# Global attention's maxima: transposed rows moved into the last PSUM bank, and an earlier copy of the V sum out of PSUM

## The chip, the cores and the metric

One Trainium2 chip, all 8 of its cores, one program launched once. The metric is the device time in microseconds (us) of the slowest core; a kernel's time is the median of its runs. Every core is assigned one of two roles. In this kernel four cores (0, 2, 4 and 6) have the role called LOW and run for about 1850 to 1864 us; the other four (1, 3, 5 and 7, role HIGH) are done after about 580 us. So the LOW cores set the time, and the page and the rows below are of core 4 unless another core is named.

## The reference, cut to what matters

The input x is 2 images of 384 channels and 96 x 96 pixels. After a group norm, half of the heads attend within windows of 2 x 2 pixels (HIGH cores). The other six heads (LOW cores) attend globally: every one of the 9216 pixels of an image is a query, the 2304 means over 2 x 2 pixels are the keys and values.

```python
q = (x.reshape(B, N, C) @ Wl_q).reshape(B, N, L_HEADS, HEAD_DIM).transpose(0, 2, 1, 3)
xp = x.reshape(Bx, Hx // WS, WS, Wx // WS, WS, C).mean(axis=(2, 4))
kv = (xp.reshape(Bx, M, C) @ Wl_kv).reshape(Bx, M, 2, L_HEADS, HEAD_DIM)
...
attn = jnp.einsum('bhnd,bhmd->bhnm', q, k) * SCALE
attn = jax.nn.softmax(attn, axis=-1)
out = jnp.einsum('bhnm,bhmd->bhnd', attn, v)
```

Both halves are projected, added to x, normed again, and a 5 x 5 depthwise convolution of displaced channels is added. The change touches the global attention alone.

## The kernel before, in words

A LOW core first makes q, k and v of its image and stores them (`low_projections`), then runs `global_attention` for all six heads, then the output projection and the convolution for its own 96 channels. `global_attention` is the stage from about 224 to 1700 us of the trace.

Tiles. A tile is one head and 1536 queries: 6 heads x 6 chunks = 36 tiles. Keys are worked on in 18 blocks of 128 lanes, two blocks making a pair, so a tile has 9 pairs. For a pair, TensorE makes 6 score units (`scores`, L1025): 128 keys x 512 queries into one of three `score_ps` banks, with two more rows of the contraction that subtract each query's maximum. ScalarE takes each unit through the exponential into `probs` (`exp`, L1087), a ring of 14 key blocks in SBUF. TensorE multiplies the probabilities with V into `out_ps` (`weigh`, L1036: 16 matmuls a pair), two pairs behind the scores: the last two pairs of a tile are weighed in pairs 0 and 1 of the next tile.

Sums. The sum over the keys is made elsewhere: GpSimd (POOL) issues a DMA that adds the second block of a pair onto the first (`join`, L1129, 768 KB) once TensorE has weighed the pair, and two joins later adds the result onto `prob_sum` (`add`, L1144). After a tile's last add, TensorE folds `prob_sum` over the lanes with a matrix of ones (`fold`, L1048) in pair 5 of the next tile, behind that pair's `weigh`. ScalarE copies the fold out (`move_sum`, L1102), VectorE inverts it (L1178, L1182, L1189 with ScalarE's L1107), and POOL multiplies it with the V sum (`divide`, L1152). The V sum itself leaves `out_ps` by ScalarE's `move_out` (L1094), placed in ScalarE's queue behind the exponential of unit `MOVE_OUT_AFTER` = 9 of the next tile. TensorE's `weigh(t, 0)`, in pair 2, waits for it, since it overwrites `out_ps`.

Maxima. Each query's maximum over the keys is needed before its tile's scores. TensorE makes the products a second time with the queries on the lanes (`max_unit`, L1012) into four banks `max_ps`, VectorE reduces them (`read_unit`, L1204). A tile has 45 such units in 9 periods of 5: four units of one bank (512 columns) and a wide one of two banks (1024 columns). The places of a period are bank 2, bank 3, banks 0 and 1 (wide), bank 2, bank 3. A unit waits until VectorE has read the unit that was last in its place. A tile's last unit lies in bank 3, and the next tile's second unit is the next one there. The units run about a tile and a half ahead: in a steady tile, the units of a later tile end with pair 3, and those of the tile after it begin with pair 4.

After a tile's last unit VectorE runs `split_max`: one reduction of the parts (L1209), a transposition of 32 x 32 blocks `tile_max` to `max_rows` (L1211, 128 x 32, both in SBUF), and a rounding of the scaled maxima to an f16 part (L1216, TENSOR_SCALAR) and an f16 remainder (L1218, SCALAR_TENSOR_TENSOR, which reads `max_rows` and the first part). Its end, `m_ready`, releases the DMAs that bring the maxima into the query ring (L953, L958). VectorE's queue is in order: the next tile's units are read only behind `split_max`.

Order of TensorE within a pair (written out by hand, `MAX_AT` = {0: 1, 2: 2, 4: 1, 5: 1}): `weigh`, the fold in pair 5, then score 0, max 0, scores 1 and 2, max 1, max 2 (two matmuls), scores 3 and 4, max 3, score 5, max 4 (one matmul, or two of 256 columns). A score unit n waits until ScalarE has drained unit n - 3. In the text below S is the start of a pair's score 0. In the first 27 pairs three extra periods of max units are spread, so that in these some pairs have two.

The DMA queue of SP loads q for tiles ahead, and k and v of the next head (four DMAs, 720 KB in all) in tiles 1, 7, 13, 19 and 25.

Of the kernel before, what the change touches and what calls it, by code (L numbers as in the profile page):

```python
# [782 lines left out]
def global_attention(nc, roles, q_dram, k_dram, v_dram, m_dram, att_dram, att_early):  # L783
# [11 lines left out]
    ALU, ACT, AX = mybir.AluOpType, mybir.ActivationFunctionType, mybir.AxisListType  # L795
# [25 lines left out]
    PERIOD = 5  # L821
# [10 lines left out]
    PV_LAG = 2  # L832
    FOLD_PAIR = 5
    FOLD_UNIT = PER_PAIR * FOLD_PAIR
    MOVE_OUT_AFTER, SPREAD_AFTER = 9, 44
    TURN_AT, BACK_AT = 6, 7
    DIVIDE_PAIR = 6
    JOIN_LEAD = 2
# [2 lines left out]
    with ExitStack() as ctx:  # L841
        def sb(name, shape, dt=f32):
            return ctx.enter_context(nc.sbuf_tensor(name, shape, dt))

        def sem(name):
            return ctx.enter_context(nc.semaphore(name))
# [7 lines left out]
        prob_sum = sb("prob_sum", [LANES, 2, QT])  # L854
        part_max = sb("part_max", [LANES, QB, PIECES + 1])
        tile_max = sb("tile_max", [LANES, 32])
        max_rows = sb("max_rows", [LANES, 32])
        max_split = sb("max_split", [LANES, 2, 32], f16)
        out_sb = sb("out_sb", [LANES, 2, QUARTER])
        sum_sb = sb("sum_sb", [LANES, QUARTER])  # L860
# [4 lines left out]
        score_ps = ctx.enter_context(nc.psum_tensor("score_ps", [LANES, SCORE_BANKS, BANK], f32))  # L865
        max_ps = ctx.enter_context(nc.psum_tensor("max_ps", [LANES, MAX_BANKS, BANK], f32))
        out_ps = ctx.enter_context(nc.psum_tensor("out_ps", [LANES, BANK], f32))

        q_in, kv_in, m_in, m_saved = sem("q_in"), sem("kv_in"), sem("m_in"), sem("m_saved")
        consts_set, filled, drained, pv_done = sem("consts_set"), sem("score_filled"), sem("score_drained"), sem("pv_done")  # L870
        paired = [sem(f"paired{i}") for i in range(3)]
        adds_done, out_moved, spread_done = sem("adds_done"), sem("out_moved"), sem("spread_done")
        inv_step, early_in, part_set = sem("inv_step"), sem("early_in"), sem("part_set")
        maxqk_done, max_read, m_ready = sem("maxqk_done"), sem("max_read"), sem("m_ready")
        o_ready, o_saved, dve_step = sem("o_ready"), sem("o_saved"), sem("dve_step")
        block = ctx.enter_context(nc.Block())
# [29 lines left out]
            i = g % PERIOD  # L906
            return (0, 2) if i == WIDE_AT else (2 + (i - (i > WIDE_AT)) % 2, 1)

        def max_freed(g):

            i = g % PERIOD
            back = (2, 2, PERIOD, 3, 3)[i]
            return g - back + 1

        def max_units(t, pair):

# [75 lines left out]
        @block.tensor  # L992
        def _(pe):
            def max_unit(g):
                t = g // MAXU
                if g % MAXU == 0:

                    pe.wait_ge(q_in, 48 * (t + 1))
                    pe.wait_ge(kv_in, 64 * (t // CHUNKS + 1))
                if max_freed(g) > 0:  # L1000

                    pe.wait_ge(max_read, max_freed(g))
                first_qb, which, piece = max_unit_of(g)
                bank, banks = max_place(g)
                if piece == "rest":
                    qb = first_qb + 2 * which - 2
                    parts = [(qb + i, PIECES * BANK, bank, i * REST, REST) for i in range(2)]
                else:
                    qb, at, count = piece
                    parts = [(first_qb + qb, (at + i) * BANK, bank + i, 0, BANK) for i in range(count)]  # L1010
                for qb, key, b, to, n in parts:
                    last = nc.tensor.matmul(max_ps[:, b, to:to + n], q_ring[0:3 * D, t % SLOTS, qb * LANES:(qb + 1) * LANES],  # L1012
                                            k_ring[0:3 * D, t // CHUNKS % 2, key:key + n], start=True, stop=True)
                last.then_inc(maxqk_done, 1)

            def scores(t, u):
                n = unit_turn(t, u)
                if u == 0:

                    pe.wait_ge(m_in, 16 * (t + 1))  # L1020
                if n >= SCORE_BANKS:

                    pe.wait_ge(drained, n - SCORE_BANKS + 1)
                kb, at = u // PER_KB, u % PER_KB * BANK
                nc.tensor.matmul(score_ps[:, n % SCORE_BANKS, :], k_ring[0:3 * D + 2, t // CHUNKS % 2, kb * LANES:(kb + 1) * LANES],  # L1025
                                 q_ring[0:3 * D + 2, t % SLOTS, at:at + BANK], start=True, stop=True).then_inc(filled, 1)

            def weigh(t, pair):

                pe.wait_ge(drained, exps_for(t, pair))  # L1030
                if pair == 0 and t > 0:

                    pe.wait_ge(out_moved, t)
                for kb in (2 * pair, 2 * pair + 1):
                    for quarter in range(4):
                        last = nc.tensor.matmul(out_ps[quarter * D:(quarter + 1) * D, 0:QUARTER], v_ring[:, t // CHUNKS % 2, kb * D:(kb + 1) * D],  # L1036
                                                slot(t, kb)[:, quarter * QUARTER:(quarter + 1) * QUARTER], start=kb == 0, stop=kb == KB - 1)
                last.then_inc(pv_done, 1)

            def fold(t):  # L1040
                n = fold_turn(t)

                pe.wait_ge(adds_done, (PAIRS - 1) * t + pairs_added(t) - 1)
                pe.wait_ge(drained, n - SCORE_BANKS + 1)
                parts = [prob_sum[:, t % 2, :]] + [slot(t, kb) for kb in range(2 * pairs_added(t), KB)]
                for i, part in enumerate(parts):
                    for quarter in range(4):
                        last = nc.tensor.matmul(score_ps[quarter * D:(quarter + 1) * D, n % SCORE_BANKS, 0:QUARTER], ones[:, :],  # L1048
                                                part[:, quarter * QUARTER:(quarter + 1) * QUARTER], start=i == 0, stop=i == len(parts) - 1)
                last.then_inc(filled, 1)  # L1050

            with pe.If(roles["tensor"] == LOW):
                for g in range(MAX_FIRST):
                    max_unit(g)

                pe.wait_ge(consts_set, 3)
                for t in range(TILES):
                    for pair in range(PAIRS):
                        due = list(max_units(t, pair))
                        doubled = len(due) > PERIOD  # L1060
                        if pair >= PV_LAG:
                            weigh(t, pair - PV_LAG)
                        elif t > 0:
                            weigh(t - 1, PAIRS + pair - PV_LAG)
                        if t > 0 and pair == FOLD_PAIR:
                            fold(t - 1)
                        for i in range(PER_PAIR):
                            scores(t, PER_PAIR * pair + i)
                            for _ in range(MAX_AT.get(i, 0) + (doubled and i < PERIOD)):
                                if due:  # L1070
                                    max_unit(due.pop(0))
                for pair in range(PAIRS - PV_LAG, PAIRS):
                    weigh(TILES - 1, pair)
                fold(TILES - 1)
# [96 lines left out]
        def _(dve):  # L1171
# [19 lines left out]
            def read_unit(g):  # L1191
                dve.wait_ge(maxqk_done, g + 1)
                if g % MAXU == 0:

                    dve.wait_ge(dve_step, SMALL * (g // MAXU) + 1)
                first_qb, which, piece = max_unit_of(g)
                bank, banks = max_place(g)
                if piece == "rest":
                    qb = first_qb + 2 * which - 2
                    out, src = part_max[:, qb:qb + 2, PIECES], max_ps[:, bank, :].rearrange("p (c k) -> p c k", k=REST)  # L1200
                else:
                    qb, at, count = piece
                    out, src = part_max[:, first_qb + qb, at:at + 1], max_ps[:, bank:bank + banks, :].rearrange("p b k -> p (b k)")
                nc.vector.tensor_reduce(out, src, AX.X, ALU.max).then_inc(max_read, 1)  # L1204

            def split_max(t):

                dve.wait_ge(max_read, MAXU * (t + 1))
                nc.vector.tensor_reduce(tile_max[:, 0:QB], part_max[:, :, :], AX.X, ALU.max).then_inc(dve_step, 1)  # L1209
                dve.wait_ge(dve_step, SMALL * t + 2)  # L1210
                nc.vector.transpose(max_rows[:, :], tile_max[:, :]).then_inc(dve_step, 1)  # L1211
                dve.wait_ge(dve_step, SMALL * t + 3)
                if t > 0:

                    dve.wait_ge(m_saved, 64 * t)
                nc.vector.tensor_scalar(max_split[:, 0, :], max_rows[:, :], -1.0 / STEP, None, ALU.mult).then_inc(dve_step, 1)  # L1216
                dve.wait_ge(dve_step, SMALL * t + 4)
                nc.vector.scalar_tensor_tensor(max_split[:, 1, :], max_rows[:, :], -1.0 / STEP, max_split[:, 0, :],  # L1218
                                               ALU.mult, ALU.subtract).then_inc(m_ready, 1)
# [439 lines left out]
```

## Time and profile before

| | us |
|---|---|
| median of 3 runs | 1863.71 |
| lowest, highest | 1860.02, 1914.21 |
| the profiled execution, its own time | 1865.27 |
| its span from first to last instruction (core 4, the slowest) | 1863.5 |
| spans of cores 0, 2, 6 | 1851.2, 1852.4, 1856.1 |
| spans of cores 1, 3, 5, 7 | 579.4, 581.1, 579.0, 582.7 |

The span leaves out 1.8 us of the profiled execution's own time, and that time is 1.6 us over the median. Starts in the rows are in us from the start of the span; PE is TensorE's matmuls, PEld its weight loads, which run beside matmuls; DVE is VectorE, ACT is ScalarE. In a timeline a row holds a start, a duration, an engine, a line, an operation and the tiles that it writes and reads; rows of like instructions are merged (x5), and square brackets hold the idle time before the first of them with what ended it. A row of the table of stretches holds the stretch, its length, the busy us (and instructions) of PE, PEld, DVE, ACT and POOL, the granted clock of TensorE as a part of its full 2.4 GHz, the mean busy share of the 16 DMA engines, and GB/s.

### The profile page before, as it was taken

The page shows a single profiled execution, that of the slowest core. Times are in us where ns is not written, and L with a number is a line of the kernel's source. Part 1 is how long each engine was busy: PE and PEld are TensorE (multiplying, and loading weights), DVE is VectorE, ACT ScalarE, POOL GpSimd, SP SyncE. Part 2 cuts the span into 40 slices and gives each one's busy share as a digit, 9 for nine tenths or more (in the row PEclk, how much of TensorE's full clock was granted, in tenths as well). Part 3 has the DMA queues.
Part 4 walks back from the last instruction along what each step waited for, and adds up shares of the span by engine and source line. Part 5 has one row for each costly group of instructions (what it writes and reads, how often), then busy time and mean ns, then how long its engine had stood idle before and what let it go on. Part 6 is the DMA issues. An engine that isn't in the chain of part 4 may idle for free. (4 is left out here: it accounts for less than half of the span.)

```text
span 1863.5 us, 28465 instructions; the slowest of 8 cores (579.0 to 1863.5 us)
## 1 busy us (share of the span) xinstructions
PE 1620.4 (87%) x10762; PEld 641.3 (34%) x10762; DVE 1545.7 (83%) x2195; ACT 1152.4 (62%) x2196; POOL 1398.7 (75%) x678
## 2 busy tenths in 40 slices
PE   0288679999999999999999999999999999998567
PEld 0155413333333333333333333333333333332147
DVE  8777598988998998988999899999899999880194
ACT  1244306667776777766777776777676777776452
POOL 2244204789988999988899988999898899889540
PEclk9989858999999999999999999999999999998778
DMA  9554306889999999999999999999999999999597
GB/s 298 203 165 141 105 13 119 176 166 195 194 194 198 190 189 190 196 194 196 185 191 187 197 201 193 193 191 187 197 195 193 188 194 184 203 204 193 113 236 153
DMA packets 110314, 339.98 MB, mean 182 GB/s; under 512 B 48602, under 2 KB 55546, under 8 KB 108922
## 3 DMA queue, kind: packets, MB, share of 16 engines
q0 software_dynamic: 46224, 252.47, 69.5%
q1 hardware_dynamic: 63722, 84.74, 15.8%
q8 instruction: 87, 1.43, 0.3%
q10 hardware_dynamic: 224, 0.88, 0.1%
q14 instruction: 57, 0.47, 0.1%
HBM read 59.72 MB, written 25.88 MB: 46 GB/s over the span
## 5 line engine op out<-in xcount | busy, mean ns | idle before, releaser
L1204 DVE TENSOR_REDUCE part_max<-max_ps 128x1 f32<-128x512 f32 (+2 forms) x1620 | 1184.4, 790 | 144.3 <-PE max_ps L1012 142.7
L1087 ACT ACTIVATE probs<-score_ps 128x512 f32<-128x512 f32 x1944 | 1001.1, 604 | 407.8 <-PE score_ps L1025 404.4
L1144 POOL TENSOR_TENSOR prob_sum<-prob_sum,probs 128x1536 f32<-128x1536 f32 x249 | 1007.8, 4047 | 5.8 <-DMA probs<-probs 5.5
L1012 PE MATMUL max_ps<-k_ring,q_ring 96*128 96x512 f16 (+1 forms) x2160 | 651.2, 369 | 70.6 <-DVE part_max L1204 59.9
L1025 PE MATMUL score_ps<-q_ring,k_ring 98*128 98x512 f16 x1944 | 645.0, 385 | 6.4 <-ACT probs L1087 3.4
L1129 POOL DMA_DIRECT2D probs<-probs x321 | 418.4, 1311 | 205.4 <-PE out_ps L1036 186.3
L1036 PE MATMUL out_ps<-probs,v_ring 128*32 128x384 f32 x5184 | 495.5, 501 | 10.8 <-ACT out_sb L1094 10.8
L1025 PEld LDWEIGHTS score_ps<-q_ring,k_ring 98*128 98x128 f16 x1944 | 187.7, 97 | 490.2 <-ACT probs L1087 314.1
L1012 PEld LDWEIGHTS max_ps<-k_ring,q_ring 96*128 96x128 f16 x2160 | 211.2, 98 | 276.4 <-DVE part_max L1204 113.0
L1036 PEld LDWEIGHTS out_ps<-probs,v_ring 128*32 128x32 f32 x5184 | 139.7, 110 | 225.0 <-issue 153.1
L1144 POOL TENSOR_TENSOR prob_sum<-probs 128x1536 f32<-128x1536 f32 x36 | 133.4, 3705 | 13.0 <-issue 12.7
L715 POOL TENSOR_TENSOR lxl<-lxn,lxh 128x1536 f16<-128x1536 f32 x18 | 58.0, 3237 | 80.2 <-ACT lxh L691 80.2
L648 PE MATMUL lring_ps<-lxh,wh 128*96 128x512 f16 x108 | 46.6, 431 | 39.7 <-issue 21.4
L1102 ACT ACTIVATE sum_sb<-score_ps 128x384 f32<-128x384 f32 x36 | 17.7, 491 | 83.3 <-PE score_ps L1048 83.3
L1152 POOL TENSOR_TENSOR o_norm<-out_sb,recip 128x384 f32<-128x384 f32 x36 | 57.2, 1588 | 9.3 <-DVE recip L1189 9.3
L1178 DVE STREAM_TRANSPOSE sum_t<-sum_sb 128x384 f32<-128x384 f32 x36 | 20.5, 570 | 50.4 <-ACT sum_sb L1102 50.4
L1216 DVE TENSOR_SCALAR max_split<-max_rows 128x32 f16<-128x32 f32 x36 | 57.3, 1593 | 1.4 <-DVE max_rows L1211 0.2
L246 PE MATMUL g_ps<-mean_sq,to_g 128*32 128x2 f32 x6 | 0.5, 192 | 58.2 <-DVE mean_sq L201 58.2
L648 PE MATMUL lring_ps<-lxl,wh 128*96 128x512 f16 x108 | 46.0, 426 | 0.0
L648 PE MATMUL lring_ps<-lxh,wl 128*96 128x512 f16 x108 | 45.4, 420 | 0.0
L691 ACT CAST lxh<-lxn 128x1536 f16<-128x1536 f32 x18 | 26.3, 1468 | 28.5 <-DVE lxn L264 28.5
L264 DVE TENSOR_SCALAR lxn<-x_ring,mean_rstd 128x768 f32<-128x768 f32 x36 | 39.2, 1135 | 5.3 <-PEq L291 5.3
(139 smaller groups left out, 794.6 us busy)
## 6 DMA issues: line engine op xcount, KB each, us to landing
probs<-probs POOLq DMA_DIRECT2D x321, 768.0 KB, 7.9
pieces<-x SPq DMA_DIRECT2D x9, 1536.0 KB, 22.0
x_ring<-x SPq DMA_DIRECT2D x18, 768.0 KB, 7.6
q_ring<-q_parts SPq DMA_DIRECT2D x108, 96.0 KB, 6.4
q_parts<-q_st SPq DMA_DIRECT2D x24, 288.0 KB, 2.8
attention_out<-o_norm SPq DMA_DIRECT2D x36, 192.0 KB
att_late<-attention_out SPq DMA_DIRECT2D x4, 1152.0 KB, 19.4
xb<-x_mine SPq DMA_DIRECT2D x6, 576.0 KB, 21.9
```

The costliest lines, as they stand in the source:

```text
L264: last = nc.vector.tensor_scalar(dst[:, dy], src[:, dy], mean_rstd[:, ct, 0:1], mean_rstd[:, ct, 1:2], ALU.subtract, ALU.mult)
L648: last = nc.tensor.matmul(ring_ps[0:M, bank, 0:width], (wh, wl)[a][:, ct, col + mt * M:col + (mt + 1) * M], moving, start=m == 0, stop=m = ...
L715: nc.gpsimd.tensor_tensor(xl[:, s % 2, ct, :], xn[:, ct, :], xh[:, s % 2, ct, :], ALU.subtract).then_inc(xl_done, 1)
L1012: last = nc.tensor.matmul(max_ps[:, b, to:to + n], q_ring[0:3 * D, t % SLOTS, qb * LANES:(qb + 1) * LANES], k_ring[0:3 * D, t // CHUNKS % ...
L1025: nc.tensor.matmul(score_ps[:, n % SCORE_BANKS, :], k_ring[0:3 * D + 2, t // CHUNKS % 2, kb * LANES:(kb + 1) * LANES], q_ring[0:3 * D + 2, ...
L1036: last = nc.tensor.matmul(out_ps[quarter * D:(quarter + 1) * D, 0:QUARTER], v_ring[:, t // CHUNKS % 2, kb * D:(kb + 1) * D], slot(t, kb)[: ...
L1087: nc.scalar.activation(probs[:, kb % RING, at:at + BANK], score_ps[:, n % SCORE_BANKS, :], ACT.Exp, scale=SCALE).then_inc(drained, 1)
L1129: pool.dma_start(slot(t, 2 * pair), slot(t, 2 * pair + 1), accum_op=ALU.add).then_inc(paired[turn % 3], 16)
L1144: nc.gpsimd.tensor_tensor(whole, first, slot(t, 2 * pair), ALU.add).then_inc(adds_done, 1)
L1152: nc.gpsimd.tensor_tensor(o_norm[:, :], out_sb[:, t % 2, :], recip[:, :], ALU.mult).then_inc(o_ready, 1)
L1204: nc.vector.tensor_reduce(out, src, AX.X, ALU.max).then_inc(max_read, 1)
L1216: nc.vector.tensor_scalar(max_split[:, 0, :], max_rows[:, :], -1.0 / STEP, None, ALU.mult).then_inc(dve_step, 1)
```

## The change

1. `max_rows` is no longer a tensor in SBUF but the first 32 columns of `max_ps` bank 3, the bank that held the tile's last unit. The transposition L1211 now writes PSUM, and L1216 and L1218 read `max_rows` from PSUM.
2. TensorE must not overwrite the bank before it is read: where the unit that was last in a place ended a tile, the next unit there now waits for `m_ready` (the end of L1218) and not for that unit's own reduction. This concerns the second unit of each tile.
3. The bookkeeping follows: the reductions of a tile's last unit count a semaphore of their own (`last_read`), all others `max_read`, and `split_max` waits for both. All other waits of `max_unit` name the same events as before.
4. `MOVE_OUT_AFTER` goes from 9 to 6: ScalarE copies the V sum out behind the exponential of the first score unit of pair 1 (the tile's seventh), not behind its fourth.

```diff
-    MOVE_OUT_AFTER, SPREAD_AFTER = 9, 44
+    MOVE_OUT_AFTER, SPREAD_AFTER = 6, 44
...
-        max_rows = sb("max_rows", [LANES, 32])
...
+        max_rows = max_ps[:, MAX_BANKS - 1, 0:32]
...
+        last_read = sem("last_read")
...
-        def max_freed(g):
-
-            i = g % PERIOD
-            back = (2, 2, PERIOD, 3, 3)[i]
-            return g - back + 1
+        def last_in_slot(g):
+
+            return g - (2, 2, PERIOD, 3, 3)[g % PERIOD]
+
+        def reads_through(g):
+
+            return g + 1 - (g + 1) // MAXU
+
+        def ends_tile(g):
+            return g % MAXU == MAXU - 1
...
-                if max_freed(g) > 0:
-
-                    pe.wait_ge(max_read, max_freed(g))
+                old = last_in_slot(g)
+                if old >= 0 and ends_tile(old):
+                    pe.wait_ge(m_ready, old // MAXU + 1)
+                elif old >= 0:
+
+                    pe.wait_ge(max_read, reads_through(old))
...
-                nc.vector.tensor_reduce(out, src, AX.X, ALU.max).then_inc(max_read, 1)
+                nc.vector.tensor_reduce(out, src, AX.X, ALU.max).then_inc(last_read if ends_tile(g) else max_read, 1)
...
-                dve.wait_ge(max_read, MAXU * (t + 1))
+                dve.wait_ge(max_read, (MAXU - 1) * (t + 1))
+                dve.wait_ge(last_read, t + 1)
```

## Rows read from the trace of the kernel before

**Rows 1.** Table of stretches: three tiles, split to split.

```profile
394.20:432.60 38.40, 38.10 (x267) 14.10 (x266) 34.71 (x53) 28.58 (x57) 34.92 (x19) 1.00 0.93 186
432.60:472.30 39.70, 38.32 (x267) 14.03 (x266) 36.05 (x52) 28.68 (x57) 36.36 (x19) 1.00 0.96 192
...
591.50:634.10 42.60, 40.07 (x268) 14.39 (x267) 37.24 (x53) 28.68 (x57) 37.55 (x19) 0.96 0.96 194
```

**Rows 2.** Who waited for whom, 350 to 1700 us: total, times, longest.

```profile
PE max_ps L1012 <- DVE part_max L1204: 43.1, 32, 3.6
...
PE score_ps L1048 <- POOL prob_sum L1144: 4.2, 3, 2.6
```

**Rows 3.** Instructions on max_split, whole span: ns shortest/median/longest, starts.

```profile
L1216 DVE TENSOR_SCALAR max_split<-max_rows x36: 181/1623/4062, 266.5 to 1678.8; 128x32 f16<-128x32 f32 x36
L1218 DVE SCALAR_TENSOR_TENSOR max_split<-max_rows,max_split x36: 191/192/4156, 266.8 to 1680.3; 128x32 f16<-128x32 f32 x36
```

**Rows 4.** The page's costliest groups: busy us, mean ns, idle before.

```profile
L1216 DVE TENSOR_SCALAR max_split<-max_rows 128x32 f16<-128x32 f32 x36 | 57.3, 1593 | 1.4 <-DVE max_rows L1211 0.2
```

**Rows 5.** Timeline of DVE and POOL: an early split and a regular one.

```profile
307.56 4.03 DVE L1218 SCALAR_TENSOR_TENSOR max_split<-max_rows,max_split 128x32 f16<-128x32 f32 x1
...
711.65 3.95 POOL L1144 TENSOR_TENSOR prob_sum<-prob_sum,probs 128x1536 f32<-128x1536 f32 x1
...
713.53 0.22 DVE L1209 TENSOR_REDUCE tile_max<-part_max 128x12 f32<-128x60 f32 x1
...
714.03 1.63 DVE L1216 TENSOR_SCALAR max_split<-max_rows 128x32 f16<-128x32 f32 x1
```

**Rows 6.** Timeline of PE: first scores of three pairs, and a wait.

```profile
709.18 0.39 PE L1025 MATMUL score_ps<-q_ring,k_ring 98*128 98x512 f16 x1
...
713.32 0.39 PE L1025 MATMUL score_ps<-q_ring,k_ring 98*128 98x512 f16 x1
...
716.54 0.39 PE L1012 MATMUL max_ps<-k_ring,q_ring 96*128 96x512 f16 x1 [1.10 <-DVE part_max L1204]
...
719.53 0.39 PE L1025 MATMUL score_ps<-q_ring,k_ring 98*128 98x512 f16 x1
```

**Rows 7.** Timeline of the one steady split whose L1216 was short.

```profile
394.02 0.39 PE L1025 MATMUL score_ps<-q_ring,k_ring 98*128 98x512 f16 x1
...
394.73 0.26 DVE L1216 TENSOR_SCALAR max_split<-max_rows 128x32 f16<-128x32 f32 x1
394.90 0.81 PE L1012 MATMUL max_ps<-k_ring,q_ring 96*128 96x512 f16 x3
...
398.87 0.39 PE L1025 MATMUL score_ps<-q_ring,k_ring 98*128 98x512 f16 x1
```

**Rows 8.** VectorE operations with an operand in PSUM or SBUF beside a busy POOL.

```profile
L264 DVE TENSOR_SCALAR lxn<-x_ring,mean_rstd x36: 667/672/3459, 70.7 to 192.5; 128x768 f32<-128x768 f32 x36
...
L762 DVE SCALAR_TENSOR_TENSOR q_st<-lring_ps,q_st x36: 674/686/689, 89.5 to 214.9; 96x512 f16<-96x512 f32 x36
```

**Rows 9.** Groups by shape: reductions from PSUM, 350 to 1700 us: busy us, mean ns.

```profile
L1204 DVE TENSOR_REDUCE part_max<-max_ps 128x1 f32<-128x512 f32 x990 | 654.9, 684 | 126.6 <-PE max_ps L1012 126.5
L1204 DVE TENSOR_REDUCE part_max<-max_ps 128x1 f32<-128x1024 f32 x297 | 360.8, 1215 | 0.6 <-PE max_ps L1012 0.6
```

**Rows 10.** Timeline of pair 1 of a tile: the copy out of the V sum.

```profile
702.15 0.10 PEld L1025 LDWEIGHTS score_ps<-q_ring,k_ring 98*128 98x128 f16 x1 [0.21 <-ACT probs L1087]
...
702.97 0.50 ACT L1094 ACTIVATE out_sb<-out_ps 128x384 f32<-128x384 f32 x1
703.34 1.10 ACT L1087 ACTIVATE probs<-score_ps 128x512 f32<-128x512 f32 x2
...
703.61 1.50 PE L1036 MATMUL out_ps<-probs,v_ring 128*32 128x384 f32 x16 [0.30 <-ACT out_sb L1094]
```

**Rows 11.** Core 0, timeline of POOL: adds around one load of k and v.

```profile
837.17 3.44 POOL L1144 TENSOR_TENSOR prob_sum<-probs 128x1536 f32<-128x1536 f32 x1 [3.36 <-issue]
...
875.17 3.45 POOL L1144 TENSOR_TENSOR prob_sum<-probs 128x1536 f32<-128x1536 f32 x1 [1.71 <-issue]
```

## The prediction

> **What bounds the kernel now.** I read the spans of the cores first: the four LOW cores are alone for two thirds of the time, and some 1400 us of it is the global attention, 36 tiles one after another. So the question is what one tile costs. The table of stretches, cut from split to split [rows 1], shows a regular tile of 39.7 us in which TensorE is busy 38.3, VectorE 36.1, POOL 36.4, at full clock, with the DMA engines busy for 0.96 of it. Four things are nearly full; which one ends last must be read inside the tile. The list of waits [rows 2] gives the answer: matmuls waited 43.1 us in 32 stalls, about one a tile, for VectorE's reading of the maxima. For POOL's last add they waited 4.2 us in all.
>
> The undisturbed pair takes 4.14 us (709.18 to 713.32) [rows 6], and here TensorE streams without a gap. The pair in which the split falls takes 6.21 (713.32 to 719.53) [rows 6]. The fold's 8 matmuls are 0.64 of it (a weighing's 16 take 1.50, 0.22 of it the tail of the last, the rest 0.08 each [rows 10]), so the stall is 6.21 - 4.14 - 0.64 = 1.43 us. Its cause is one instruction. L1216 rounds 32 columns in 181 ns when it is free, but has a median of 1623 ns and reaches 4062; L1218, likewise 191 ns, twice took over 4 us [rows 3, 5]. The regular L1216 starts at 714.03 and ends at 715.66, just behind POOL's add (711.65 + 3.95 = 715.60) [rows 5]. So VectorE waits for POOL's add to end, and the next tile's units wait behind it. Once, at 394.73, no such wait came: L1216 took 0.26, the pair 4.85 (394.02 to 398.87) [rows 7], and the tile 38.4 instead of 39.7 [rows 1]. One us of this wait costs one us of tile.
>
> **Part 1: max_rows in PSUM.** Does the wait go? Rows speak for it. A TENSOR_SCALAR with both operands in SBUF (L264) ranges from 667 to 3459 ns; a SCALAR_TENSOR_TENSOR of the same stage with one operand in PSUM and one in SBUF (L762) stays within 674 to 689 in 36 of 36 [rows 8]. The 1287 reductions from PSUM mean 684 and 1215 ns under a POOL that is nearly always adding [rows 9]. After the change L1216 reads PSUM, and L1218 PSUM and one SBUF tile, as L762. I therefore take 0.19 us for each; the other end, a wait that stays, is a rival.
>
> The Trainium skill states the mechanism (SBUF — State Buffer, Who interferes with whom): a VectorE instruction with at most one SBUF input, outside the 2-port modes, does not contend with GpSimd, while tensor_scalar between SBUF tiles may enter such a mode; by that rule, too, both waits vanish.
>
> What is removed: L1216 is 57.3 us over 36 [rows 4], less 36 x 0.18 = 6.5, gives 50.8. The two long L1218 give 4.03 + 4.16 - 0.38 = 7.8 [rows 3, 5]. Together 58.6 us, all on the path by the tile of 394.
>
> Is an access to PSUM dearer? 1024 columns take 1215 ns and 512 take 684, so 512 columns are 531 and the fixed part is 153 [rows 9]. The reduction of 60 columns from SBUF took 0.22 [rows 5], which is 62 plus 154 to 158. No difference; I take the transposition, L1216 and L1218 as they are (0.21, 0.18, 0.19). Bounds: from nothing to 0.1 us for each of the three, 0 to 11 us over 36 tiles. The Trainium skill speaks against this (VectorE: DVE Perf Modes, The TRN2 errata): its table has 120 cycles fixed for PSUM to SBUF against 58 for SBUF to SBUF. By an estimate from that table the two reads would add 0.13 us a tile, some 5 us in all; the rows above show no such step, and the sum goes without it.
>
> **Part 2: the new wait.** The next tile's second unit now waits for m_ready. TensorE wants it at S + 0.88 (394.90 - 394.02) [rows 7]. L1216 starts at S + 0.71 [rows 5 to 7]. With 0.19 for it, 0.19 for L1218 and 0.03 between, m_ready comes at S + 1.12; the release of a waiting matmul takes about 0.1 (the old stall ended at 716.54 [rows 6]: L1216's end at 715.66, 0.2 for L1218, 0.6 for reading the first unit, and that), so it starts at S + 1.22: 0.34 late. Queued behind it are the wide unit, scores 3 to 5 and the next weighing, and behind those the exponentials, so this is on the path. The old stall at max 3 (1.10 us in [rows 6]) is then gone: the first unit is read from S + 1.03 to 1.67, max 3 is due only at S + 2.3. The tile of 394 already contains 0.06 of stall (4.85 - 4.14 - 0.64), so the price is 0.28 a tile, 35 x 0.28 = 9.8 us. Bounds: 0 (if the release is seen sooner and the order absorbs it) to 0.5, that is 0 to 18. The separate semaphore adds no instruction on an engine's datapath, one wait of VectorE on itself: nothing.
>
> **Part 3: the earlier copy.** Now the copy (702.97) delays the next exponential to 703.34, 0.37 us, and TensorE's weighing waits 0.30 for it [rows 10]. Behind the first exponential, out_moved comes 1.5 us sooner and this 0.30 goes. But the exponentials of units 7 and 8 then come 0.37 later, and scores 10 and 11 need their banks: score 10's weight load already starts only when ScalarE lets it, at 702.15 [rows 10], with about 0.12 us before its matmul is due. So 0.25 to 0.31 us is lost there. I take 0 for this edit; bounds -0.1 to +0.1 a tile, -4 to +4 us. The cover of the copy is gone, one stall replaces another. No DMA moves with it, and ScalarE, busy 28.7 of 39.7 us [rows 1], has 1.2 us idle a pair to catch up in.
>
> **What is late next.** A regular tile becomes 38.37 + 0.28 = 38.6 us. POOL needs 38.00 us from one tile's first add to the next's when it never waits for TensorE (837.17 to 875.17 on core 0, of which 1.71 is a wait for a DMA) [rows 11]. DMA engines busy 0.96 of 39.7 are busy 38.1. Both fit, barely. They don't where k and v are loaded, in five tiles: there a join landed late and POOL idled 3.36 us [rows 11]. Before, the split's stall often hid that; now the fold waits for the add. I take 1.3 us for each, between 0 and the 3.36: +6.5 us. On the other side, long stalls also lowered the clock (42.6 us at a granted 0.96 [rows 1], where VectorE was busy only 1.2 us more, of the extra 2.9); there are three such tiles, and I credit 5 us, bounds 0 to 6.
>
> **Sum.** -58.6 + 9.8 + 0 + 6.5 - 5 = -47.3 us. From the profiled execution's 1865.3: 1818.0; it lies 1.6 over the median, so 1816.4 against 1863.7. The slowest core may be another then, a few us either way. I take 1817, 2.5% less. Faster or slower by 2% (37 us) is about what a measurement of this kernel can tell from no change. The cover of terms gives the case's own range: 1806 to 1828.
>
> **Rivals.**
> (a) The DMA engines become the bound. For: 0.96 busy [rows 1], and every join counts. Against: the tile of 394 ran in 38.4 us at 0.93. If they can't do better than they do now, regular tiles stay near 39.2 to 39.7, and only the long stalls and part of the rest are saved, about 20 us: 1845. Chance 0.12.
> (b) POOL's chain (join lands, add, join) is late by so much around the five loads that folds wait in the following tiles too. For: the 38.00 us of [rows 11] leave only 0.6 us a tile to recover in. Against: folds have waited for POOL three times only [rows 2]. Half a us over 30 tiles lost: 1832. Chance 0.12.
> (c) The change doesn't do what it says: the rounding still waits for POOL's add, whatever its source. Then TensorE stands at the second unit and not at max 3. m_ready stays at S + 2.56 (L1216 ends at 715.66, L1218 0.2 later); the unit starts at S + 2.66 in place of S + 0.88, 1.78 late against 1.43 now, 0.35 worse, 13 us over 36: 1877. It decides on the side of slower as soon as the chain from S + 0.71 to m_ready is longer than 1.5 us. Against it stand [rows 8, 9]. Chance 0.06.
> (d) The copy out is dearer than thought: if scores 10 and 11 lost the whole 0.37 and the next exponentials too, 0.4 a tile, 14 us: 1831. Chance 0.05.
>
> **Chances.** The forecast has 0.65. Faster by over 2% means under 1826.4: nearly all of the forecast's part and a quarter of (b) and (d), 0.66. Within 2%: the rest of these and (a) and (c), 0.31; beyond +2% only what I haven't seen, 0.03. The range for 8 in 10 takes in (b), (d) and the bounds: 1806 to 1838.
>
> **What would show it.** Right: L1216 and L1218 near 190 ns in all 36, none above 300; PE's wait for part_max L1204 down from 43 us to a few, and in its place about 0.3 us a tile at L1012 released by L1218; regular splits 38.6 us apart; the wait of out_ps for out_sb gone and a small one of score_ps for probs in its place; DMA share 0.98 or more. Wrong: L1216 still in steps of POOL's adds (c), tiles above 39 with joins landing later than before (a), waits of L1048 for POOL well above 4 us (b).

## The result, and the profile after

The changed kernel takes 1817.2 us against 1862.1 for the kernel before, measured beside it, a ratio of 0.976 (95% interval 0.973 to 0.979); a second measurement (change_again) gave 0.974 (0.970 to 0.977). The prediction was 1817, or 47 us less; measured were 45 and, in the second, 52 us (1820.1 against 1872.2). Here and below medians are of all runs, while ratios and their intervals leave out the runs in which the cores of one die were over 1% longer at a lower clock. The profiled execution took 1817.95 us; its slowest core is now core 0, with a span of 1816.2. All rows "after" are of core 0.

The lines named below moved down by 9 or 10: maxima units are L1021, scores L1034, weighing L1045, fold L1057, copy out L1103, reductions L1213, the split L1219 to L1228, adds L1153. Instructions on max_split over the whole span (ns shortest/median/longest):

```profile
L1226 DVE TENSOR_SCALAR max_split<-max_ps x36: 191/192/192, 267.4 to 1633.0; 128x32 f16<-128x32 f32 x36
L1228 DVE SCALAR_TENSOR_TENSOR max_split<-max_ps,max_split x36: 190/191/192, 267.6 to 1633.2; 128x32 f16<-128x32 f32 x36
```

Against [rows 3] both are at their shortest in all 36 tiles: 57.3 us of rounding [rows 4] are 6.9 now. The timeline of a regular split and of the next pair's first score, DVE and PE:

```profile
427.03 0.39 PE L1034 MATMUL score_ps<-q_ring,k_ring 98*128 98x512 f16 x1
...
427.31 0.22 DVE L1219 TENSOR_REDUCE tile_max<-part_max 128x12 f32<-128x60 f32 x1
...
427.56 0.23 DVE L1221 STREAM_TRANSPOSE max_ps<-tile_max 128x32 f32<-128x32 f32 x1
427.82 0.19 DVE L1226 TENSOR_SCALAR max_split<-max_ps 128x32 f16<-128x32 f32 x1
428.05 0.19 DVE L1228 SCALAR_TENSOR_TENSOR max_split<-max_ps,max_split 128x32 f16<-128x32 f32 x1
...
428.30 0.82 PE L1021 MATMUL max_ps<-k_ring,q_ring 96*128 96x512 f16 x3 [0.22 <-DVE max_split L1228]
...
432.21 0.39 PE L1034 MATMUL score_ps<-q_ring,k_ring 98*128 98x512 f16 x1
```

The pair of the split takes 5.18 us (427.03 to 432.21) and took 6.21 [rows 6]. The wait at max 3 is gone, and the new one stands at the second unit: it starts at S + 1.27, not at S + 0.88, 0.39 us late. The square bracket says 0.22, since it counts from when the matmul before it ended; the delay of the stream is read from start to start. The reduction that opens the split starts at S + 0.28, and started at S + 0.21 in the kernel before (713.53 against 713.32) [rows 5, 6]: the part on why the prediction was right comes back to this. The pair with the copy out:

```profile
414.28 0.39 PE L1034 MATMUL score_ps<-q_ring,k_ring 98*128 98x512 f16 x1
...
415.26 0.49 ACT L1103 ACTIVATE out_sb<-out_ps 128x384 f32<-128x384 f32 x1
...
415.63 2.57 ACT L1096 ACTIVATE probs<-score_ps 128x512 f32<-128x512 f32 x5
...
416.29 0.10 PEld L1034 LDWEIGHTS score_ps<-q_ring,k_ring 98*128 98x128 f16 x1 [0.60 <-ACT probs L1096]
...
416.78 0.10 PEld L1034 LDWEIGHTS score_ps<-q_ring,k_ring 98*128 98x128 f16 x1 [0.38 <-ACT probs L1096]
...
418.75 0.39 PE L1034 MATMUL score_ps<-q_ring,k_ring 98*128 98x512 f16 x1
```

Here the weighing waits no longer [rows 10], but scores 10 and 11 do, longer than the 0.21 and 0.27 that their loads always wait: the pair takes 4.47 us, 0.33 over 4.14. Three stretches of the changed kernel (same columns as [rows 1]): a regular tile, the last full one, and a tile after a load of k and v:

```profile
504.60:543.30 38.70, 38.38 (x268) 13.87 (x267) 34.67 (x53) 28.69 (x57) 36.45 (x19) 1.00 1.00 200
1590.20:1632.40 42.20, 38.94 (x268) 13.59 (x267) 34.83 (x52) 28.70 (x57) 35.84 (x19) 1.00 0.96 200
853.40:893.10 39.70, 38.55 (x268) 13.73 (x267) 34.66 (x53) 28.69 (x57) 37.78 (x21) 1.00 1.00 200
```

Regular tiles are 38.65 us apart (39.73 before). TensorE is busy as before, VectorE 1.4 us less, and the DMA engines went from 0.96 to 1.00 of a shorter tile. A join now takes a median of 8.5 us from issue to landing, and took 8.0 before. The list of waits, 340 to 1660 us:

```profile
POOL probs L1138 <- PE out_ps L1045: 30.8, 24, 4.3
...
PE max_ps L1021 <- DVE max_split L1228: 6.9, 31, 0.2
...
PE score_ps L1057 <- POOL prob_sum L1153: 5.7, 6, 2.6
...
PE score_ps L1034 <- ACT probs L1096: 3.0, 6, 1.4
...
PE max_ps L1021 <- DVE part_max L1213: 1.3, 1, 1.3
```

43.1 us of waiting for VectorE's reductions [rows 2] are 1.3, with 6.9 at the new place. Core 0's thirty tiles from the fifth split to the 35th went from 1200.5 to 1162.9 us. By cores, the spans of 0, 2, 4 and 6 fell by 35, 48, 51 and 44 us: ahead of those tiles the two splits with a wait of 4 us are gone everywhere, but core 0 had a first tile of 41.4 us against 37.6 (see the last section), and behind them some was given back. The metric fell from core 4's time before to core 0's after.

### The profile page after: what moved, and what is told of

It reads as the page before. It is cut to its first block and busy times, and to the rows that moved or that the text cites. A ratio compares the mean times of both kernels' runs of the same rounds, so it can differ in the third digit from the quotient of the medians.

```text
span 1816.2 us, 28501 instructions; the slowest of 8 cores (577.2 to 1816.2 us)
## 1 busy us (share of the span) xinstructions
PE 1613.6 (89%) x10762; PEld 632.8 (35%) x10762; DVE 1485.6 (82%) x2195; ACT 1151.7 (63%) x2196; POOL 1393.5 (77%) x678
## 5 line engine op out<-in xcount | busy, mean ns | idle before, releaser
L1213 DVE TENSOR_REDUCE part_max<-max_ps 128x1 f32<-128x512 f32 (+2 forms) x1620 | 1184.9, 790 | 151.2 <-PE max_ps L1021 149.4
L1153 POOL TENSOR_TENSOR prob_sum<-prob_sum,probs 128x1536 f32<-128x1536 f32 x249 | 1008.2, 4049 | 6.3 <-DMA probs<-probs 6.0
L1021 PE MATMUL max_ps<-k_ring,q_ring 96*128 96x512 f16 (+1 forms) x2160 | 650.6, 369 | 33.3 <-DVE part_max L1213 14.9
L1034 PE MATMUL score_ps<-q_ring,k_ring 98*128 98x512 f16 x1944 | 650.0, 385 | 11.8 <-ACT probs L1096 5.7
L1138 POOL DMA_DIRECT2D probs<-probs x321 | 424.3, 1337 | 125.1 <-PE out_ps L1045 111.3
L1045 PE MATMUL out_ps<-probs,v_ring 128*32 128x384 f32 x5184 | 489.8, 496 | 0.0
L1034 PEld LDWEIGHTS score_ps<-q_ring,k_ring 98*128 98x128 f16 x1944 | 187.6, 97 | 507.7 <-ACT probs L1096 328.7
L1021 PEld LDWEIGHTS max_ps<-k_ring,q_ring 96*128 96x128 f16 x2160 | 209.1, 99 | 224.9 <-DVE part_max L1213 37.9
L1045 PEld LDWEIGHTS out_ps<-probs,v_ring 128*32 128x32 f32 x5184 | 136.1, 109 | 218.2 <-issue 144.8
L1153 POOL TENSOR_TENSOR prob_sum<-probs 128x1536 f32<-128x1536 f32 x36 | 125.0, 3473 | 49.2 <-issue 49.1
L1161 POOL TENSOR_TENSOR o_norm<-out_sb,recip 128x384 f32<-128x384 f32 x36 | 58.6, 1628 | 9.3 <-DVE recip L1198 9.3
L762 DVE SCALAR_TENSOR_TENSOR q_st<-lring_ps,q_st 96x512 f16<-96x512 f32 x36 | 24.5, 682 | 21.0 <-ACT q_st L677 21.0
```

Of the source, the lines that this page charges most:

```text
L1138: pool.dma_start(slot(t, 2 * pair), slot(t, 2 * pair + 1), accum_op=ALU.add).then_inc(paired[turn % 3], 16)
L1153: nc.gpsimd.tensor_tensor(whole, first, slot(t, 2 * pair), ALU.add).then_inc(adds_done, 1)
L1161: nc.gpsimd.tensor_tensor(o_norm[:, :], out_sb[:, t % 2, :], recip[:, :], ALU.mult).then_inc(o_ready, 1)
L1213: nc.vector.tensor_reduce(out, src, AX.X, ALU.max).then_inc(last_read if ends_tile(g) else max_read, 1)
```

## The experiments

All are compared with the kernel before, measured beside them.

**Each part alone.** rows_only is the change with

```diff
-    MOVE_OUT_AFTER, SPREAD_AFTER = 6, 44
+    MOVE_OUT_AFTER, SPREAD_AFTER = 9, 44
```

> Only the transposed maxima in PSUM; the copy out of the V sum stays behind the tenth unit. Theory (all of the gain is VectorE's freed rounding): regular tiles 38.7 us apart (38.65 with both parts, plus 0.37 - 0.33 for the other copy stall), 47 to 20 us less than before in all, ratio 0.976 like the whole change. Rival (the earlier copy carries part of the gain): regular tiles 39.0 or more and a ratio above 0.98.

Measured: 0.974 (0.972 to 0.976), regular tiles 38.70 us. copy6_only is the kernel before with that line the other way round.

> Only the earlier copy out of the V sum, on the kernel before. Theory (one stall replaces another): regular tiles 39.69 instead of 39.73 us, the pair with the copy 4.47 instead of 4.51, total 1 to 2 us less, ratio 0.999. Rival (the weighing's wait was worth its whole 0.30 to 0.37 us): regular tiles 39.4, 12 us less, ratio 0.993.

Measured: 0.9997 (0.9987 to 1.0007), regular tiles 39.7 as before. On core 0 the pair with the copy takes 4.47 us (median), as expected, but the split's pair 6.23 and not 6.19: VectorE's wait for POOL's add takes the 0.04 back. So the transposed maxima carry the whole gain. The earlier copy is worth 0.05 us a tile in the changed kernel and nothing that shows in the time.

**Does an operation with two SBUF inputs wait?** remainder_sbuf keeps everything and lets only the remainder read SBUF again:

```diff
                 nc.vector.transpose(max_rows[:, :], tile_max[:, :]).then_inc(dve_step, 1)
+                nc.vector.transpose(rows_sb[:, :], tile_max[:, :]).then_inc(rows_set, 1)
...
-                nc.vector.scalar_tensor_tensor(max_split[:, 1, :], max_rows[:, :], -1.0 / STEP, max_split[:, 0, :],
+                nc.vector.scalar_tensor_tensor(max_split[:, 1, :], rows_sb[:, :], -1.0 / STEP, max_split[:, 0, :],
```

> The whole change, but the rows are transposed a second time, into SBUF, and the remainder (the SCALAR_TENSOR_TENSOR) reads them there, so it has two SBUF inputs again; the rounding still reads PSUM. Theory (an operation with two SBUF inputs waits for POOL's add like the old rounding): the rounding stays at 0.19, the remainder takes about 1.2 to 1.4 us in regular tiles, and since TensorE now stands at the second unit, regular tiles are 39.7 + 0.3 = 40.0 us, total 1865 to 1880, not faster than before. Rival (only the rounding's form waits, the remainder waits only when an add begins between the two): remainder 0.19, tiles 38.65 + 0.25 for the added transposition = 38.9, ratio 0.981.

Measured: 1.006 (1.004 to 1.008), 1874.8 us, regular tiles 39.8. The timeline of its core 0 around a regular split:

```profile
512.69 4.15 POOL L1154 TENSOR_TENSOR prob_sum<-prob_sum,probs 128x1536 f32<-128x1536 f32 x1
...
514.51 0.39 PE L1035 MATMUL score_ps<-q_ring,k_ring 98*128 98x512 f16 x1
...
515.44 0.19 DVE L1229 TENSOR_SCALAR max_split<-max_ps 128x32 f16<-128x32 f32 x1
515.66 1.23 DVE L1231 SCALAR_TENSOR_TENSOR max_split<-rows_sb,max_split 128x32 f16<-128x32 f32 x1
...
516.95 0.82 PE L1022 MATMUL max_ps<-k_ring,q_ring 96*128 96x512 f16 x3 [1.40 <-DVE max_split L1231]
...
520.87 0.39 PE L1035 MATMUL score_ps<-q_ring,k_ring 98*128 98x512 f16 x1
```

The rounding from PSUM stays at 0.19 while POOL adds (512.69 to 516.84); the remainder, started at 515.66, ends at 516.89, 0.05 us behind the add. Moving one operand of 32 columns from PSUM to SBUF gives back the whole gain and more. The Trainium skill states it so (SBUF — State Buffer, Who interferes with whom): a VectorE instruction with two SBUF inputs contends with a GpSimd instruction that reads SBUF; the trace agrees, 1.23 us against 0.19. The second transposition is not the cause: it puts the rounding 0.14 us later (S + 0.93 against S + 0.79), and the wait for the end of the add covers that. The old rounding had one SBUF input only; for that form the change itself is the test, with 0.19 us in 36 of 36. This is also rival (c) made real: the pair takes 6.36 us, 0.15 more than before and not 0.35, since it is the last operation that waits and not the last but one. The total expected was right, the 40.0 us for a tile too high by 0.2.

**What the new wait costs.** wide_bank puts the rows into the wide unit's second bank, where only that unit's second matmul must wait:

```diff
-        max_rows = max_ps[:, MAX_BANKS - 1, 0:32]
+        max_rows = max_ps[:, 1, 0:32]
...
-                    pe.wait_ge(m_ready, old // MAXU + 1)
+                    pe.wait_ge(last_read, old // MAXU + 1)
...
                 for qb, key, b, to, n in parts:
+                    if b == 1 and g >= MAXU and g % MAXU == WIDE_AT:
+                        pe.wait_ge(m_ready, g // MAXU)
```

> The whole change, with the transposed maxima in the wide unit's second bank, so that only that unit's second matmul waits for m_ready, due at S + 1.31 us against a release at S + 1.2. Theory (the wait at the second unit costs 0.40 us a tile): the split's pair takes 4.14 + 0.64 + 0 to 0.06 us, regular tiles 38.3 us, total 10 to 13 us under the change's, ratio to before near 0.970. Rival (the stall only moves, to the reading of the first units or to a DMA bound): regular tiles stay at 38.6, ratio 0.976.

Measured: 0.973 (0.972 to 0.975), 1813.2 us. Regular tiles are 38.33 us, 0.32 less, as the first theory has it: in its timeline the second and third units start at S + 0.88 (501.99 against 501.11), and 0.08 us remain at the pair's last unit.

```profile
501.11 0.39 PE L1036 MATMUL score_ps<-q_ring,k_ring 98*128 98x512 f16 x1
...
501.99 0.81 PE L1023 MATMUL max_ps<-k_ring,q_ring 96*128 96x512 f16 x3
...
505.97 0.39 PE L1036 MATMUL score_ps<-q_ring,k_ring 98*128 98x512 f16 x1
```

But the total is not 10 to 13 us lower. Against rows_only, measured beside it (1813.6), nothing. Core 0's thirty tiles take 1159.0 us, 3.9 less than in the change and not 9.6.

**What the copy costs.** copy8 is the change with MOVE_OUT_AFTER = 8.

> The whole change, with the copy behind the ninth unit (MOVE_OUT_AFTER = 8). Theory (the copy costs what it delays: units 8 and 9 are needed early by scores 11 and 12, unit 10 only by the next pair): neither scores 10 and 11 nor the weighing wait, the pair with the copy takes 4.14 to 4.20 us, regular tiles 38.3 to 38.4 us, total 8 to 11 us under the change's, ratio to before near 0.971. Rival (DMA engines, at a share of 1.00 in a tile of 38.65 us, are the bound already): regular tiles stay at 38.6, ratio 0.976.

Measured: 0.974 (0.972 to 0.976), 1813.6 us. The pair with the copy takes 4.14 us, tiles 38.33; again the tile is as expected, and the total is not. Part of what was gained in regular tiles went in the others: the two tiles after core 0's third load take 38.93 and 39.86 us in copy8 and 39.08 and 39.69 in the change, 2.13 us over two regular tiles of 38.33 against 1.47 over two of 38.65. Core 0's thirty tiles are 5.5 us shorter than in the change, not 30 x 0.32 = 9.6. Its last full one is 2.1 longer, but that tile differs as much between two executions of the changed kernel (42.20 us on core 0 here, 43.58 in change_again). The rest is hidden because only the slowest core counts: averaged over the four LOW cores and the runs behind the ratio, the spans are 1810.1 us in rows_only, 1807.6 in copy8 and 1807.1 in wide_bank. So both edits do make the cores 2.5 to 3.0 us faster, less than the total can tell.

**Where it goes.** wide_bank_copy8 has both edits.

> Both improvements at once: maxima in the wide unit's second bank, copy behind the ninth unit. Theory (TensorE's own stream of 37.90 us is the shortest tile, but POOL's chain of 38.0 us and the joins' DMAs stand just beside it): undisturbed tiles 38.0 us, and what they gain is mostly given back around the loads of k and v; total 2 to 6 us under either alone, ratio to before 0.970 to 0.973. Rival (no other bound yet): 0.32 us on each of 33 tiles more, 10 us under either alone, ratio 0.968. Rival (DMA bound at the 38.65 us x 1.00 of the changed kernel, 38.3 reached): tiles stay at 38.3 and the ratio at 0.974.

Measured: 0.972 (0.969 to 0.975), 1812.9 us; its best regular tiles take 38.00, others 38.1 to 38.7. It is the fastest point value of a complete kernel, but its interval overlaps with that of the change (0.970 to 0.977 in its second measurement): faster than the kernel before beyond doubt, not shown to be faster than the change. Its list of waits, core 0, 340 to 1660 us:

```profile
PE score_ps L1059 <- POOL prob_sum L1155: 15.8, 15, 2.9
POOL probs L1140 <- PE out_ps L1047: 8.9, 6, 2.8
```

The fold now waits for POOL's last add 15 times, 15.8 us, where it waited 5.7 us in the change; and POOL waits for TensorE only 6 times, where it waited 24. So in 15 tiles POOL's chain (add, join, landing of the join, next add) now ends last. Which part of it is the bound, these runs do not separate: the DMA engines are at 1.00 of the tile and move 200 GB/s, no more than in the changed kernel.

**Are the loads of k and v what makes tiles irregular?** one_head_kv is the change without the five later loads (DMAs of 720 KB each); it leaves out the keys and values of heads 2 to 6, every head uses the first head's.

```diff
-                    if t % CHUNKS == 1 and t // CHUNKS + 1 < HEADS:
-                        load_kv(t // CHUNKS + 1)
...
-                    pe.wait_ge(kv_in, 64 * (t // CHUNKS + 1))
+                    pe.wait_ge(kv_in, 64)
```

> The whole change without the five later loads of k and v: all heads use the first head's keys and values. Theory (irregular tiles come from those loads, whose 720 KB find the DMA engines full): tiles are 38.65 us throughout from the fourth to the thirty-third, 5 to 6 us under the change. Rival (the irregular tiles come from POOL's chain or from chance): unchanged.

Measured: 0.974 (0.971 to 0.977). On core 0 all tiles between the fifth and the 34th split are 38.65 or 38.66 but for two (38.85 and 38.93); the pair of 39.08 and 39.69 is gone. The loads are the cause of it, but over core 0's thirty tiles they are worth 2.4 us and not 5 to 6, less than the interval can tell. one_head_kv_both is wide_bank_copy8 with the same left out.

> Both improvements, and without the five later loads of k and v. Theory (without the loads nothing is given back): undisturbed tiles 37.9 to 38.0 us throughout, 20 to 25 us under the change without those loads, that is near 1790. Rival (POOL's chain or the joins limit even an undisturbed tile): 38.3 us, 11 us under it.

Measured: 0.967 (0.964 to 0.970), 1804.9 us. Tiles start at 38.00 and then lie between 38.0 and 38.6 without any load, 38.2 on average: not the 38.0 of the theory, nor the steady 38.3 of its rival. Against one_head_kv it gains 0.7%, 10 us by the medians of the runs behind the ratios (1804.9 against 1814.8): the rival's 11, and not 20 to 25. So even undisturbed, tiles of 38.0 can't be held. POOL's idle time before its adds, core 0, 340 to 1660 us, first in one_head_kv, then in one_head_kv_both:

```profile
POOL prob_sum L1151 <- issue: 20.6, 18, 6.0
```

```profile
POOL prob_sum L1153 <- issue: 65.1, 32, 7.2
```

POOL itself is not full then: in one_head_kv_both a join lands at 732.52 and the add that had waited for it starts at 732.65, after 1.86 us of idle time, and the next such add starts at 770.79, 38.14 us later. The chain through the joins is what limits the tile; whether a faster add or a faster join would shorten it was not tried.

**The last tiles.** early_last is the change with the two loads of 1152 KB of the attention's output moved from tiles 32 and 33 to behind the last tile.

```diff
-                    c = t - (TILES - CHUNKS) - 2
-                    if 0 <= c < EARLY:
...
                 save_o(TILES - 1)
+                for c in range(EARLY):
```

> The whole change, but the two loads of 1152 KB that bring the first two chunks of the attention's output in early (in tiles 32 and 33) are issued behind the last tile. Theory (these loads find the DMA engines full, joins land late, and fold and exponentials wait for POOL's adds): the last two full tiles take 38.7 to 39 us instead of 38.7 to 39.4 and 42.2 to 44.7, and the splits end 3 to 6 us sooner; the loads then stand exposed before the projection, so that the total may be the same or up to 10 us more. Rival (the last tiles are long for another reason, the end of the pipeline): they stay at 42 to 44 us.

Measured: 0.974 (0.970 to 0.978), the same as the change measured beside it (change_again, 0.974). The last full tile on core 4, first in change_again, then in early_last:

```profile
1595.40:1639.10 43.70, 40.51 (x268) 13.85 (x267) 34.93 (x52) 28.68 (x57) 37.26 (x20) 0.96 0.97 200
```

```profile
1595.90:1634.60 38.70, 38.38 (x268) 13.88 (x267) 34.68 (x53) 28.68 (x57) 37.12 (x19) 1.00 0.97 192
```

Without the load the tile is regular. The 5.0 us won there are lost again in what follows: from the last split to the end core 4 takes 179.2 us in change_again and 187.0 in early_last, where the loads stand exposed.

> The change itself once more, for a ratio with a closer interval. Theory (the earlier copy is worth nothing): ratio 0.974 to 0.976, the same as with the maxima alone.

Measured: 0.974 (0.970 to 0.977), 1820.1 us. The interval came out no closer than the first one.

## Why the prediction was right, and where it missed

**Part 1, right.** Taken were 0.19 us for each of the two operations and 58.6 us removed. Measured: 0.192 and 0.191, and 57.3 + 14.7 - 13.8 = 58.2 removed. rows_only shows that this carries the whole gain, remainder_sbuf that the place of the operand decides it. For the cost of PSUM the rows decided rightly: the transposition takes 0.23 in place of 0.21, the rounding 192 ns in place of 181, the remainder is unchanged. By the prediction's estimate from the Trainium skill's table (VectorE: DVE Perf Modes, The TRN2 errata) the two reads would have become 0.13 us longer; the trace has 0.01.

**Part 2, right in place, a little small.** Forecast 0.34 us late, measured 0.39. The two longer operations add 0.03. Another 0.07 comes from what the prediction put at nothing, the separate semaphore, for which VectorE waits before the split: between the end of its last reading and the split's first reduction lie 0.03 us in the kernel before and in copy6_only, and 0.10 in the changed kernel, rows_only, wide_bank and remainder_sbuf, at every regular split. That the second wait is the reason is the likely reading; no run took it alone. The release, 0.06 us and not 0.1, gives 0.04 back. The edit wide_bank takes 0.32 of it off the tile. The split's pair is 0.40 over its 4.78; net of the old 0.06 that is 12 us over 35 tiles, against the 9.8 forecast.

**Part 3, right in its value.** A value of 0 between -4 and +4 us; measured 0.05 us a tile, and a ratio of 0.9997. Forecast were 0.25 to 0.31 us lost at scores 10 and 11; the pair shows 0.33, against the 0.37 that the copy cost before.

**What is late next, mis-sized twice.** The loads of k and v were put at 6.5 us for five; four of them fall in core 0's thirty tiles, and the irregular tiles there are 3.3 us over the regular ones, of which 0.5 stays in one_head_kv without the loads. And the last tiles were not in the sum at all: the last full tile takes 41.9 to 44.7 us where core 0 took 40.8 before, 1 to 4 us back. That these two errors cancel is luck. early_last shows that the loads of 1152 KB make that tile long; why they cost more than they did in the kernel before, it does not show. The credit of 5 us for the clock was not tested, and is only seen indirectly: the tiles of 42.6 us at a granted 0.96 [rows 1] are now 38.7 to 39.7 at 1.00.

**Rivals.** (a) fell: DMA engines at a share of 0.96 had room for more, since at 1.00 the tiles are 38.65 and, at their best in wide_bank_copy8, 38.0 us. (b) did not hold in the changed kernel, but it describes what comes next: it shows in wide_bank, copy8 and above all in wide_bank_copy8. (c) fell: the rounding never waits in 36 tiles, and [rows 8] was the right witness. (d) fell; the copy costs 0.33 us a tile, in place of 0.37 before, the excess of a pair of 4.51 us.

## What to carry to other kernels

A VectorE operation of a few columns that lasts 0.2 us in one tile and 1.6 in the next may be waiting for GpSimd, and the wait shows as duration and not as idle time: compare its end with the end of GpSimd's instruction, and look at where each of its operands lies. One such operation between two stages that overlap can cost more than all its work, and moving 32 columns to PSUM frees it, if the bank's next user is far enough behind. Before trimming what is left, compare each engine's own chain with the tile: here two further edits each took 0.32 us off a regular tile, and the kernel hardly moved, since POOL's chain with its joins, at 38.0 us, was only 0.6 us shorter than the tile.

## What was not expected of the hardware

The clock of the first tile after the projections differs from core to core and execution to execution, whatever the kernel. Here is that tile on two cores of one execution of one_head_kv_both, with the same matmuls, each cut where the granted clock changes (a matmul at the cut counts on both sides); the granted clock is the last column but two. First core 2:

```profile
270.60:294.10 23.50, 21.05 (x57) 5.98 (x60) 19.56 (x29) 6.95 (x12) 0.00 (x0) 0.50 0.01 1
294.10:314.30 20.20, 20.20 (x123) 6.96 (x115) 14.85 (x20) 12.74 (x24) 6.91 (x5) 0.81 0.74 147
```

Then core 0:

```profile
265.80:282.20 16.40, 14.16 (x32) 3.70 (x32) 14.48 (x23) 3.49 (x6) 0.00 (x0) 0.50 0.01 1
282.20:303.50 21.30, 21.03 (x146) 7.93 (x146) 19.32 (x28) 15.72 (x31) 6.69 (x5) 1.00 0.70 139
```

Core 2 stays at 1.2 GHz (0.50) for 7.1 us longer and then gets 0.81 of the full clock, where core 0 gets all of it: 43.7 us of tile against 37.7. On some cores it goes on into the second and third tile. In change_again the first three tiles have a mean granted clock of 0.69, 0.85 and 0.92 on core 4, the slowest, and 0.74, 1.00 and 1.00 on core 0, and take 124.9 and 114.3 us. The slowest core sets the time, so this is as large as what the smaller edits here were after, and one reason why tiles told them apart where totals could not.
